# One PSUM bank in place of two for the top network, and a ring of five banks in place of four for the middle layer

### What is the reference?

```python
def _cin_layer(X0, Xi, W, b):
    H = W.shape[0]
    F0_, Fi = (X0.shape[1], Xi.shape[1])
    Wr = W.reshape(H, F0_, Fi)
    return jnp.einsum('hjk,bjd,bkd->bhd', Wr, X0, Xi) + b[None, :, None]
X0 = embedded_features
Ws = [(W0, b0), (W1, b1), (W2, b2)]
Xi = X0
res = []
for W, b in Ws:
    Xi = _cin_layer(X0, Xi, W, b)
    res.append(Xi.sum(axis=2))
return jnp.concatenate(res, axis=1)
...
h = jnp.concatenate([z, dense_ctx], axis=1)
h = jnp.maximum(h @ W_top1 + b_top1, 0.0)
h = jnp.maximum(h @ W_top2 + b_top2, 0.0)
y = h @ W_top3
```

### What was edited?

The top network's four steps all go through one bank, `p_tower`. The first layer's products of it that needed only early inputs were done at slot 23 into a bank of their own; now they are done at slot 26 together with the others, once the third layer's sum has been read from the bank; the second step moves from slot 30 to 31, the last from 34 to 35. The freed bank joins the ring of the quads. With five banks a quad's predecessor in its bank is the quad five back, which has the other reader, so the wait before an even quad is for VectorE and before an odd quad for ScalarE. After the last tile the top network's first layer uses bank 0 of the ring.

```diff
@@ -42,10 +42,10 @@
 Q_X2 = 7
 Q_LAYER2 = 4
 
-S_Z3, S_Z3_STEP, S_H1_EARLY, S_H1, S_H2, S_Y = 15, 5, 23, 26, 30, 34
+S_Z3, S_Z3_STEP, S_Z3_OUT, S_H1, S_H2, S_Y = 15, 5, 23, 26, 31, 35
 QUAD_J = [list(range(36, 39))] + [list(range(4 * q, 4 * q + 4)) for q in range(9)]
 SLOTS = TILES * QUADS
-RING = 4
+RING = 5
 GJ = F + 1
 C1 = TOP1 // 128
 C2 = TOP2 // 128
@@ -128,8 +128,7 @@
         p_u = [bank(f"p_u{i}") for i in range(RING)]
         p_x1 = bank("p_x1")
         p_g = bank("p_g")
-        p_z = bank("p_z")
-        p_h1 = bank("p_h1")
+        p_tower = bank("p_tower")
 
         idx_in = sem("idx_in")
         eye_in = sem("eye_in")
@@ -339,9 +338,9 @@
                 act.wait_ge(g_kept, TILES_BLOCK * (n + 1))
                 nc.scalar.activation(z2[:], g_all[:, F, :], ACT.Copy).then_inc(z3_made, 1)
                 act.wait_ge(z3_full, n + 1)
-                nc.scalar.activation(z3[:], p_z[:, 0:BLOCK_B], ACT.Identity, bias=b2d[:]).then_inc(z3_made, 1)
-
-            def tower_h1(n):
+                nc.scalar.activation(z3[:], p_tower[:, 0:BLOCK_B], ACT.Identity, bias=b2d[:]).then_inc(z3_made, 1)
+
+            def tower_h1(n, p_h1):
                 act.wait_ge(h1_full, n + 1)
                 for c in range(C1):
                     nc.scalar.activation(h1[:, c, :], p_h1[:, c * BLOCK_B:(c + 1) * BLOCK_B], ACT.Relu,
@@ -350,12 +349,12 @@
             def tower_h2(n):
                 act.wait_ge(h2_full, n + 1)
                 for c in range(C2):
-                    nc.scalar.activation(h2[:, c, :], p_z[:, c * BLOCK_B:(c + 1) * BLOCK_B], ACT.Relu,
+                    nc.scalar.activation(h2[:, c, :], p_tower[:, c * BLOCK_B:(c + 1) * BLOCK_B], ACT.Relu,
                                          bias=bt2[c]).then_inc(h2_made, 1)
 
             def tower_y(n):
                 act.wait_ge(y_full, n + 1)
-                nc.scalar.activation(y[0:1, bass.ds(BLOCK_B * n, BLOCK_B)], p_z[0:1, 0:BLOCK_B],
+                nc.scalar.activation(y[0:1, bass.ds(BLOCK_B * n, BLOCK_B)], p_tower[0:1, 0:BLOCK_B],
                                      ACT.Copy).then_inc(y_made, 1)
 
             def body(n, has_prev, has_next):
@@ -377,10 +376,10 @@
                                 need(act, z3_made, 2 * n)
                             keep_g(T - 2, (tt - 2) % TILES_BLOCK)
                         if has_prev and m == 0:
-                            if s == S_H1_EARLY:
+                            if s == S_Z3_OUT:
                                 tower_z(n - 1)
                             if s == S_H1:
-                                tower_h1(n - 1)
+                                tower_h1(n - 1, p_tower)
                             if s == S_H2:
                                 tower_h2(n - 1)
                             if s == S_Y:
@@ -406,7 +405,7 @@
             for tt in (TILES_BLOCK - 2, TILES_BLOCK - 1):
                 keep_g(TILES_BLOCK * n + tt, tt)
             tower_z(n)
-            tower_h1(n)
+            tower_h1(n, p_u[0])
             tower_h2(n)
             tower_y(n)
 
@@ -519,13 +518,20 @@
                 nc.tensor.matmul(p_x1[:], w0[0:rows, k * H:(k + 1) * H], z0[0:rows, k % Z_RING, :],
                                  start=(k == 0), stop=(k == GROUPS - 1)).then_inc(l0_added, 1)
 
+            def bank_free(T, q):
+
+                T0, q0 = divmod(QUADS * T + q - RING, QUADS)
+                if T0 < 0:
+                    return
+                if q0 % 2 == 0:
+                    pe.wait_ge(a_scaled, A_TILE * T0 + q0 // 2 + 1)
+                else:
+                    pe.wait_ge(chained, CHAIN_TILE * T0 + 4 * (q0 // 2 + 1))
+
             def quad(T, tt, q):
                 par, t = (tt // TILES) % 2, tt % TILES
 
-                if q % 2 == 0:
-                    need(pe, a_scaled, A_TILE * T + q // 2 - 1)
-                else:
-                    need(pe, chained, CHAIN_TILE * T + 4 * (q // 2 - 1))
+                bank_free(T, q)
                 js = QUAD_J[q]
                 u = p_u[(QUADS * tt + q) % RING][:, 0:len(js) * H]
                 xh = x1h[:, par, t * 128:(t + 1) * 128]
@@ -551,12 +557,12 @@
                     pe.wait_ge(g_kept, TILES_BLOCK * (n + 1))
                     pe.wait_ge(w2_in, 16)
                 for j in range(j0, j1):
-                    last = nc.tensor.matmul(p_z[:, 0:BLOCK_B], w2[:, j, :], g_all[:, j, :],
+                    last = nc.tensor.matmul(p_tower[:, 0:BLOCK_B], w2[:, j, :], g_all[:, j, :],
                                             start=(j == 0), stop=(j == F - 1))
                 if j1 == F:
                     last.then_inc(z3_full, 1)
 
-            def tower_1_early(n):
+            def tower_1_early(n, p_h1):
 
 
                 pe.wait_ge(tower_in, 64)
@@ -566,7 +572,7 @@
                     nc.tensor.matmul(o, wt1[:, 0, h], z1[:, bass.ds(BLOCK_B * n, BLOCK_B)], start=(c == 0), stop=False)
                     nc.tensor.matmul(o, wt1c[:, h], ctxt[:, bass.ds(BLOCK_B * n, BLOCK_B)], start=False, stop=False)
 
-            def tower_1_late(n):
+            def tower_1_late(n, p_h1):
                 pe.wait_ge(z3_made, 2 * (n + 1))
                 for c in range(C1):
                     o, h = p_h1[:, c * BLOCK_B:(c + 1) * BLOCK_B], slice(c * 128, (c + 1) * 128)
@@ -578,7 +584,7 @@
                 for i in range(C1):
                     pe.wait_ge(h1_made, C1 * n + i + 1)
                     for c in range(C2):
-                        last = nc.tensor.matmul(p_z[:, c * BLOCK_B:(c + 1) * BLOCK_B], wt2[:, i, c * 128:(c + 1) * 128],
+                        last = nc.tensor.matmul(p_tower[:, c * BLOCK_B:(c + 1) * BLOCK_B], wt2[:, i, c * 128:(c + 1) * 128],
                                                 h1[:, i, :], start=(i == 0 and c == 0),
                                                 stop=(i == C1 - 1 and c == C2 - 1))
                 last.then_inc(h2_full, 1)
@@ -586,7 +592,7 @@
             def tower_3(n):
                 pe.wait_ge(h2_made, C2 * (n + 1))
                 for i in range(C2):
-                    last = nc.tensor.matmul(p_z[0:1, 0:BLOCK_B], wt3[i], h2[:, i, :], start=(i == 0), stop=(i == C2 - 1))
+                    last = nc.tensor.matmul(p_tower[0:1, 0:BLOCK_B], wt3[i], h2[:, i, :], start=(i == 0), stop=(i == C2 - 1))
                 last.then_inc(y_full, 1)
 
             def prepare(M, par, s):
@@ -612,13 +618,14 @@
                             mm = (tt - 2) // TILES
                             layer2(T - 2, (tt - 2) % TILES_BLOCK, n * (MACROS // 2) + mm // 2, mm % 2)
                         if has_prev and m == 0:
-                            if S_Z3 <= s < S_H1_EARLY:
+                            if S_Z3 <= s < S_Z3_OUT:
                                 tower_z3(n - 1, S_Z3_STEP * (s - S_Z3), min(F, S_Z3_STEP * (s - S_Z3 + 1)))
-                            if s == S_H1_EARLY:
-                                tower_1_early(n - 1)
                             if s == S_H1:
-                                tower_1_late(n - 1)
+                                pe.wait_ge(z3_made, 2 * n)
+                                tower_1_early(n - 1, p_tower)
+                                tower_1_late(n - 1, p_tower)
                             if s == S_H2:
+                                pe.wait_ge(h1_made, C1 * n)
                                 tower_2(n - 1)
                             if s == S_Y:
                                 tower_3(n - 1)
@@ -635,10 +642,11 @@
             T = TILES_BLOCK * BLOCKS - 1
             pair = MACROS * BLOCKS // 2 - 1
             layer2(T - 1, TILES_BLOCK - 2, pair, 1)
-            tower_1_early(n)
+            bank_free(T + 1, 0)
+            tower_1_early(n, p_u[0])
             layer2(T, TILES_BLOCK - 1, pair, 1)
             tower_z3(n, 0, F)
-            tower_1_late(n)
+            tower_1_late(n, p_u[0])
             tower_2(n)
             tower_3(n)
```

### Where does the old version spend its time?

One profiled execution on the slowest core, in us unless ns is written; L12 is line 12 of the kernel. 1 busy time (PEld: TensorE's weight loads), 2 busy tenths in 40 slices (PEclk: granted clock), 3 DMA queues, 4 the chain that ended last, 5 costly groups with the idle time before them and its releaser, 6 DMA issues.

```text
span 722.5 us, 10598 instructions
## 1 busy us (share of the span) xinstructions
PE 657.1 (91%) x2856; PEld 490.3 (68%) x2856; DVE 574.4 (79%) x1495; ACT 414.9 (57%) x1369; POOL 442.1 (61%) x372
## 2 busy tenths in 40 slices
PE   0079999999999999999999999999999999999998
PEld 0047676777678776767678767676768877676667
DVE  5049898989894798999995598999997589998870
ACT  3025666666662666657663466766664475666651
POOL 6737777777773477786865358686765366344440
PEclk9999999999999999999999999999999999999999
DMA  6247404040403003021211202213030300300000
GB/s 206 66 137 261 122 11 119 6 120 4 121 6 109 16 3 117 10 86 40 75 52 49 74 4 61 66 31 96 18 109 17 95 16 18 105 2 5 0 2 1
DMA packets 39055, 44.33 MB, mean 61 GB/s; under 512 B 17427, under 2 KB 22253, under 8 KB 38867
## 3 DMA queue, kind: packets, MB, share of 16 engines
q1 hardware_dynamic: 33363, 42.34, 19.3%
q0 software_dynamic: 5632, 1.31, 2.0%
HBM read 8.86 MB, written 0.00 MB: 12 GB/s over the span
## 4 chain that ended last, share of the span: by engine, by line
PE 71%; DVE 15%; issue 4%; POOL 4%; ACT 3%; DMA 2%; SPq 1%; POOLq 0%; DVEq 0%
PE p_u L535 16%; PE p_u L537 15%; PE p_u L536 15%; PE p_x L519 12%; DVE parts L450 8%; DVE x2t L458 5%; PE p_z L554 5%; PE p_g L545 4%; POOL emb L258 3%; DVE z L421 2%; ACT x1f L308 1%; ACT x1h L313 1%; PE p_z L581 1%; PE p_h L567 1%; PE p_h L566 1%
## 5 line engine op out<-in xcount | busy, mean ns | idle before, releaser
L332 ACT ACTIVATE prod<-p_u,x0t 128x128 f32<-128x128 f32 x1024 | 291.9, 369 | 151.6 <-PE p_u L537 151.2
L535 PE MATMUL p_u<-w1h,x1h 128*128 128x512 f32 (+1 forms) x640 | 307.3, 480 | 25.7 <-DVE parts L450 23.4
L450 DVE SCALAR_TENSOR_TENSOR parts<-p_u,x0t,parts 128x128 f32<-128x128 f32 x1024 | 284.0, 343 | 56.1 <-PE p_u L537 54.3
L537 PE MATMUL p_u<-w1h,x1l 128*128 128x512 f32 (+1 forms) x640 | 250.2, 391 | 0.0
L536 PE MATMUL p_u<-w1l,x1h 128*128 128x512 f32 (+1 forms) x640 | 249.7, 390 | 0.0
L258 POOL DMA_INDIRECT emb<-table_in,idx_all x176 | 190.1, 1080 | 51.2 <-issue 47.1
L274 POOL TENSOR_TENSOR parts<-parts,prod 128x512 f32<-128x512 f32 x128 | 169.2, 1322 | 71.3 <-ACT prod L332 59.6
L535 PEld LDWEIGHTS p_u<-w1h,x1h 128*128 128x128 f32 x640 | 120.6, 188 | 84.6 <-DVE parts L450 48.6
L269 POOL TENSOR_TENSOR parts<-prod 128x512 f32<-128x512 f32 x64 | 82.7, 1292 | 135.4 <-ACT prod L332 134.8
L536 PEld LDWEIGHTS p_u<-w1l,x1h 128*128 128x128 f32 x640 | 121.4, 190 | 42.9 <-issue 20.2
L537 PEld LDWEIGHTS p_u<-w1h,x1l 128*128 128x128 f32 x640 | 120.6, 189 | 26.2
(11 more groups left out here) (37 smaller groups left out, 180.0 us busy)
## 6 DMA issues: line engine op xcount, KB each, us to landing
fac_b<-xx SPq DMA_DIRECT2D x96, 234.0 KB
fac_a<-xx SPq DMA_DIRECT2D x48, 78.0 KB
emb<-table_in,idx_all POOLq DMA_INDIRECT x176, 2.7
g_all<-w_in SPq DMA_DIRECT2D x3, 832.0 KB, 9.4
xx<-xx SPq DMA_DIRECT2D x32, 78.0 KB
fac_b<-xx SPq DMA_DIRECT2D x16, 156.0 KB
w<-w_in SPq DMA_DIRECT2D x1, 2496.0 KB, 9.9
bd<-x0t SPq DMA_DIRECT2D x128, 10.0 KB, 1.9
```

The source lines that it names most:

```text
L332: last = nc.scalar.activation(dst[:, i * H:(i + 1) * H], u[:, i * H:(i + 1) * H], ACT.Copy, scale=x0t[:, par, t, j:j + 1])
L450: nc.vector.scalar_tensor_tensor(out=chain[:, p, i, :], in0=u[:, i * H:(i + 1) * H], scalar=x0t[:, par, t, j:j + 1], in1=add, op0=ALU.mult ...
L535: nc.tensor.matmul(u, xh, wh, start=True, stop=False)
L537: nc.tensor.matmul(u, xl, wh, start=False, stop=True).then_inc(u_full, 1)
```

### How long did it take before?

| what | value |
|---|---|
| median of three runs | 725.35 us |
| profiled execution | 724.48 us |
| its span | 722.5 us |
| TensorE products busy | 657.1 us (91%) |
| VectorE busy | 574.4 us (79%) |
| ScalarE busy | 414.9 us (57%) |
| GpSimd busy | 442.1 us (61%) |
| the middle layer's three products (L535, L536, L537) on the chain that ended last | 15%, 15%, 16% of the span |
| VectorE's scaled sums (L450) on that chain | 8% |
| VectorE's folding reduction (L458) on that chain | 5% |

### Faster or slower?

Change in run time: -4.1%.

The changed kernel took 696.87 us (median of four runs, 693.75 to 697.59); the kernel before, beside it, took 724.93 us (median of four runs, 723.96 to 726.55). The medians lie 28.1 us, or 3.9%, apart; the ratio on record is 0.9591, with a 95% interval of 0.9565 to 0.9616. The profiled execution took 697.1 us, its span is 695.2 us.

The account below looks back on a forecast made before the run. The prediction took TensorE to carry the time, losing it where VectorE had not read out a bank, with VectorE's own room as second bound. It summed 725.35 - 20 + 4 + 0.5 to about 710 us, range 701 to 721 us.

Parts of the forecast that it names:

- regrouping the top network: Top network: the first half of its first layer moves three quads later into one lump; claimed to cost 0 to 1 us.
- TensorE has no gap at all where the top network is done: Stretches with the top network: TensorE busy 40.00 of 40 us, so only the other stretches can gain.
- Every stall shrinks by about 0.70 us ... 31 times 0.65 is about 20 us removed: TensorE's 31 waits for VectorE's chained sums, 23.4 us in all, mean 0.75 us: about 20 us removed.
- TensorE may run one quad further ahead, and every stall shrinks by about 0.70 us: Middle layer's quads: an even quad waits for VectorE's quad five back, not four; each stall loses about 0.70 us.
- Its wait for the copy of x1 ... stays: VectorE's wait, 19.8 us in 16 times, was taken as fixed, leaving some 1.7 us in 40 usable, 19 us over twelve macros.
- The 4 us taken off because VectorE falls behind in lumps: VectorE's folding reduction and products: lumps make the next bank come late, so 4 us of the gain is not found.
- The rival, in which the stalls only move to the next even quad: VectorE is the true limit and the top network's lump costs 1 us in each of four blocks: near 728 us; slower 0.05.

### Why the prediction named the right cause and too small a gain

**The main cause.** With five banks in the ring, TensorE may run one quad (three products of the middle layer into one bank) further ahead of VectorE's read-out. That alone carries the gain: with all five banks in use but VectorE held to the quad four back as before the change, the kernel took 728.98 us; with ScalarE held so instead, 694.2 us; with the change 696.87 us. A macro without top network shortened from 37.98 to 35.98 us, and of the 2.14 us of stalls in it 0.15 us are left.

**That the gain is in the ring and not in the top network's regrouping: right.** The forecast took 0 to 1 us for regrouping the top network. Done alone, with four banks in the ring, it took 725.8 us against 725.9 (ratio 0.9998, 0.9975 to 1.0021). But the forecast said too that TensorE has no gap at all where the top network is done, so that only the other stretches can gain. The 40 us that it read this from end ahead of the macro's end: each of the three had one stall there, shown as 0.86 us, and where the clock stayed up such a macro went from 53.36 to 52.40 us.

**"Every stall shrinks by about 0.70 us ... 31 times 0.65 is about 20 us removed": mis-sized.** The term measured about 29 us: the 27.3 us of the span, and 1.6 us that a fall of the clock took back (below). The forecast took the profile's idle time, 23.4 us in 31 times, for the size of the stalls. Idle time is counted from modelled ends: products start 0.23 us apart but are shown 0.39 us long, so 0.16 to 0.17 us of every stall is hidden under the product before it, and the restart takes another 0.1 us. The stalls shown as 0.50 and 0.89 us cost 0.77 and 1.16 us, and one of 0.21 us was shown as nothing. A macro with 1.39 us of shown idling became 1.98 us shorter.

**"TensorE may run one quad further ahead, and every stall shrinks by about 0.70 us": right only where nothing stands between the two quads.** In the last macro's tiles, where no next macro is prepared, a stall was 0.86 to 0.89 us idle in the kernel before and is 0.17 to 0.21 us now, just one quad (0.70 us) less; the tiles there went from 8.51 to 7.82 us each. These lines of TensorE's timeline after show two of these tiles:

```profile
648.82 0.50 PE L541 MATMUL p_u<-w1h,x1h 128*128 128x512 f32 x1 [0.17 <-DVE parts L449]
...
656.64 0.50 PE L541 MATMUL p_u<-w1h,x1h 128*128 128x512 f32 x1 [0.17 <-DVE parts L449]
```

In the other macros more lies between the odd quad that waited before and the even one that waits now. Behind the first stall these are the last product of the next macro's first layer and the product of `layer2`, 1.16 us, and this stall is gone. Behind the second they are four transpositions, 0.23 us. VectorE frees the bank just as late behind TensorE as before: in both kernels the waiting quad starts 1.17 us after VectorE began its eight sums (329.85 to 331.02, 319.17 to 320.34), which is 1.05 to 1.06 us after the odd quad could have begun. The even quad could have begun 0.70 + 0.23 us after the odd one, so 0.13 us is left.

**"Its wait for the copy of x1 ... stays", and so VectorE leaves room for only 19 us: this step failed.** The wait was not fixed; it hung on the stall. TensorE's first stall (0.77 us) stood one quad ahead of the last product of the next macro's first layer; that product releases ScalarE's two copies (`x1f`, `x1h`), and these release VectorE. Before, VectorE waited 1.12 us there; these are TensorE, ScalarE and VectorE in the kernel before:

```profile
321.86 1.11 DVE L450 SCALAR_TENSOR_TENSOR parts<-p_u,x0t,parts 128x128 f32<-128x128 f32 x4
...
323.82 1.02 PE L519 MATMUL p_x<-z,w 78*128 78x512 f32 x2
...
324.88 0.69 ACT L308 ACTIVATE x1f<-p_x,cols 128x512 f32<-128x512 f32 x1 [1.17 <-PE p_x L519]
...
325.60 0.63 ACT L313 ACTIVATE x1h<-x1f 128x512 fp32r<-128x512 f32 x1
...
326.26 0.69 DVE L427 TENSOR_TENSOR x1l<-x1f,x1h 128x512 fp32r<-128x512 f32 x1 [1.12 <-ACT x1h L313]
```

and the same in the kernel after:

```profile
312.16 1.11 DVE L449 SCALAR_TENSOR_TENSOR parts<-p_u,x0t,parts 128x128 f32<-128x128 f32 x4
...
313.14 1.02 PE L518 MATMUL p_x<-z,w 78*128 78x512 f32 x2
...
314.20 0.69 ACT L307 ACTIVATE x1f<-p_x,cols 128x512 f32<-128x512 f32 x1 [0.42 <-PE p_x L518]
...
314.92 0.63 ACT L312 ACTIVATE x1h<-x1f 128x512 fp32r<-128x512 f32 x1
...
315.59 0.69 DVE L426 TENSOR_TENSOR x1l<-x1f,x1h 128x512 fp32r<-128x512 f32 x1 [0.25 <-ACT x1h L312]
```

With the first stall gone the product starts 0.98 us behind VectorE's sums of the row above it, where it was 1.96 us, and VectorE waits 0.25 us. So VectorE gets from these sums to the eight that the second stall waits for in 7.01 us (312.16 to 319.17), where it took 7.99 us (321.86 to 329.85). The 0.98 us between is what the first stall and the small delay ahead of it had cost TensorE (0.77 + 0.21 us): VectorE kept up with a TensorE that no longer stood still. Over the kernel this wait went from 19.8 to 9.5 us; with VectorE held to the quad four back it was 19.9 us again, with ScalarE held so 9.3 us. So the room that the forecast gave VectorE, 19 us, was no bound, as about 29 us were found: a part of VectorE's idle time before was an echo of TensorE's own stalls. VectorE is nearly full now, busy 34.57 of 35.99 us.

**The 4 us taken off because VectorE falls behind in lumps: mostly not found.** VectorE does still come late behind its folding reduction, but only 0.13 us of it reaches TensorE in a macro without top network. More is left in the first macro (a wait of 1.12 us) and in the last one's tiles (0.17 to 0.21 us each as shown); the about 29 us are what was gained with these left in.

**The forecast of 710 us** erred by 13 us in all: about 9 us because the stalls were larger than shown and most fell by more than one quad, 4 us for the lumps and 0.5 us for the top network, less the 1.6 us that the clock took back; the last microsecond or so is within the spread of the runs. The rival, in which the stalls only move to the next even quad, came about in the move and not in the size: what is left of the second stall stands before the next even quad, with 0.13 us, and so does the one in each tile of the last macro, shown as 0.17 to 0.21 us where it was 0.86 to 0.89 us.

### What carries over to other kernels?

Where a ring of buffers has two readers in turn, ask what its depth gives the slower reader; here that was all of the gain. Test it by adding one reader's tighter wait at a time, which needs no other buffer. Measure a stall of TensorE from start to start against the undisturbed spacing, not by the idle time shown; here a macro lost 2.14 us in stalls for 1.39 us shown. Count what TensorE does between the quad that waited and the one that waits after the change: here 0.23 us of transpositions came on top of the quad's 0.70 us. And before idle time of the second busiest engine is booked as its limit, ask whether that idle time itself comes from the stalls that are about to go.

The Trainium skill advises, page "Perfetto Trace Analysis", section "Matmul Optimizations", to use all eight banks of PSUM. Both kernels use all eight, and with one left unused (the top network's change alone) the time was that of the kernel before, 725.8 against 725.9 us; what counted here is which work holds them: a bank that the top network could do without was worth 28 us in the ring.

### What did the hardware show that was not expected?

In the kernel after, one of the three macros with the top network took 53.98 us where the other two took 52.4. In it the granted clock fell to 0.50, the lower of its two levels (1.2 GHz), for some 3 us, amid the products of the top network's first layer, while TensorE ran without a gap:

```profile
core 0: us, PE busy (x) PEld busy (x) DVE busy (x) ACT busy (x) POOL busy (x), PEclk, DMA share, GB/s
224.00:228.50 4.50, 4.50 (x21) 3.02 (x19) 2.84 (x6) 1.48 (x6) 1.26 (x1) 1.00 0.41 133
229.00:232.00 3.00, 3.00 (x14) 3.00 (x15) 0.00 (x0) 0.00 (x0) 0.00 (x0) 0.50 0.00 0
232.50:236.00 3.50, 3.50 (x15) 2.52 (x15) 1.97 (x5) 3.24 (x12) 1.12 (x1) 1.00 0.00 0
```

It costs 1.6 us. The profiles of the top network's change alone, of VectorE held to four quads and of three banks have one such macro each (54.95 us against 53.34, 55.00 against 53.34 to 53.41, 56.24 against 54.7); those of the kernel before and of ScalarE held to four quads have none. The change put these products into one lump, but with the top network's change alone the median was that of the kernel before. The kernel before has such a fall too, for some 3 us from 703 us on, in the last block's top network, and its nineteen executions beside these runs had mean granted clocks from 0.998 (722.85 us) down to 0.988 (730.47 us). So whether the lump brings a fall about stays open.
